# Attention: the turned block copied ahead of a tile's factors, and head 0's keys and values built in the query stage

## The diff under test

1. In attention VectorE's copy `Pt<-pTC` of group n-2 stands ahead of the factors of a tile that ended at n-1, instead of behind them.
2. Head 0's keys and values are built in stage A between rope rounds 1 and 2, in the two banks `ptr`, and ScalarE copies all 16 blocks out, into `W`. The weights for it are loaded ahead of the rope weights. Stage C starts with the scores; heads from 1 on alternate between two buffers as before. The loads of the output weights, which overwrite `W`, wait for the end of head 0, and the loads of the heads' weights are numbered anew.

```diff
--- before.py
+++ after.py
@@ -168,6 +168,8 @@
         wqd_sl = [W[:, 21504 + 2048 * i:23552 + 2048 * i] for i in range(5)]
         wr_sl = [W[:, 3072 * i:3072 * i + 3072] for i in range(2)]
         wu_sl = [W[:, 6144 + 1536 * i:7680 + 1536 * i] for i in range(4)]
+        K0, V0 = W[:, 12288:16384], W[:, 16384:20480]
+        wkg0 = W[:, 20480:21504]
         xo4 = OH[:].rearrange("p (t c k) -> p t c k", t=8, c=NDC)
         pkv = [ps(f"pkvA{i}", [128, 1024], stA) for i in range(2)]
         ptr = [ps(f"ptrA{i}", [128, 512], stA) for i in range(2)]
...
@@ -277,6 +282,8 @@
                     gps.wait_ge(a_mm, 2 * (rc - 5) + 2)
                 gps.dma_start(wqd_sl[rc % 5], wqd[rc]).then_inc(p_wqd[rc % 5], 16)
             gps.wait_ge(p_mm, 32)
+            gps.dma_start(wkg0.rearrange("p (c o) -> p c o", c=NKC),
+                          wku_r[:, :, 0:256]).then_inc(p_wkg, 16)
             load_wr(0)
             load_wr(1)
             for h in range(4):
@@ -323,6 +330,30 @@
                                   kvn[c % 2][:, rc * 128:rc * 128 + 128], ident[:])
                 ten.transpose(dst[0:64, 512:640], krn[c % 2][:], ident[:]
                               ).then_inc(p_tr, 1)
+
+            def first_head():
+
+                ten.wait_ge(p_te, 32)
+                ten.wait_ge(p_wkg, 16)
+                for k in range(16):
+                    if k >= 2:
+                        ten.wait_ge(p_ble, k - 1)
+                    dst = ptr[k % 2]
+                    for rc in range(NKC):
+                        if k < 8:
+                            mm = ten.matmul(
+                                dst[:], wkg0[:, rc * 256:rc * 256 + 128],
+                                kvc_bf[:, rc * S + k * 512:rc * S + k * 512 + 512],
+                                start=(rc == 0), stop=(rc == NKC - 1))
+                    if k >= 8:
+                        for kc in range(4 * (k - 8), 4 * (k - 7)):
+                            for rc in range(NKC):
+                                mm = ten.matmul(
+                                    dst[:, kc % 4 * 128:kc % 4 * 128 + 128],
+                                    kvc_bf[:, rc * S + kc * 128:rc * S + kc * 128 + 128],
+                                    wkg0[:, rc * 256 + 128:rc * 256 + 256],
+                                    start=(rc == 0), stop=(rc == NKC - 1))
+                    mm.then_inc(p_bld, 1)
 
             for c in range(32):
                 latents(c)
@@ -366,6 +397,8 @@
                             qc_bf[:, rc * TOK + bk * 512:rc * TOK + bk * 512 + 512],
                             start=(rc == 0), stop=(rc == NRC - 1))
                 mm.then_inc(a_ru, 1)
+                if r == 1:
+                    first_head()
             for g in range(2 * NH):
                 h, tt = g // 2, g % 2
                 if g < 4:
@@ -435,6 +468,12 @@
                 if r >= 2:
                     sca.wait_ge(a_rp, r // 2)
                 sca.activation(qpe[r % 2][:], pkv[r % 2][:], AF.Copy).then_inc(a_re, 1)
+                if r == 1:
+                    for k in range(16):
+                        sca.wait_ge(p_bld, k + 1)
+                        o = k % 8 * 512
+                        sca.activation((V0 if k >= 8 else K0)[:, o:o + 512], ptr[k % 2][:],
+                                       AF.Copy).then_inc(p_ble, 1)
 
         def a_dve():
             step = Step(vec, p_step)
@@ -536,9 +575,13 @@
         def sbC(name, shape, dt):
             return sb(name, shape, dt, stC)
 
-        KT = [sbC(f"KT{i}", [128, S], BF16) for i in range(2)]
-        VK = [sbC(f"VK{i}", [128, S], BF16) for i in range(2)]
+        KT = [K0] + [sbC(f"KT{i}", [128, S], BF16) for i in range(2)]
+        VK = [V0] + [sbC(f"VK{i}", [128, S], BF16) for i in range(2)]
         wkg = [sbC(f"wkgC{i}", [128, NKC * 256], BF16) for i in range(2)]
+
+        def buf(h):
+            return 1 + h % 2 if h else 0
+
         qn_sl = [sbC(f"qnC{i}", [128, TOK], BF16) for i in range(2)]
         qp_sl = [sbC(f"qpC{i}", [128, TOK], BF16) for i in range(2)]
         P = [sbC(f"P{i}", [128, 1024], BF16) for i in range(3)]
...
@@ -631,28 +671,28 @@
 
         def c_pool():
             def load_wkg(h):
-                if h >= 2:
-                    gps.wait_ge(c_b, side_no[h - 2, 15] + 1) if h > 2 else gps.wait_ge(c_k0, 16)
+                if h >= 3:
+                    gps.wait_ge(c_b, side_no[h - 2, 15] + 1)
                 gps.dma_start(wkg[h % 2][:].rearrange("p (c o) -> p c o", c=NKC),
                               wku_r[:, :, h * 256:(h + 1) * 256]
                               ).then_inc(c_wkg[h % 2], 16)
 
-            load_wkg(0)
             gps.dma_start(tri[:], trim).then_inc(c_msk, 16)
             for i in range(2):
                 gps.dma_start(qp_sl[i][64:128, :], qpm).then_inc(c_msk, 16)
-            load_wkg(1)
-            load_wkg(2)
+            for h in range(1, 4):
+                load_wkg(h)
+            gps.wait_ge(c_pv, NG)
             for db in range(4):
                 gps.dma_start(W[:, db * 8192:(db + 1) * 8192],
                               wo_[db]).then_inc(t_wo[db], 16)
-            for h in range(3, NH):
+            for h in range(4, NH):
                 load_wkg(h)
 
         def c_pe():
             def build(h, k, dst):
                 w = wkg[h % 2]
-                ten.wait_ge(c_wkg[h % 2], 16 * (h // 2 + 1))
+                ten.wait_ge(c_wkg[h % 2], 16 * ((h + 1) // 2))
                 if k < 8:
                     for rc in range(NKC):
                         mm = ten.matmul(
@@ -684,7 +724,7 @@
                     b = 2 * g + bk
                     dst = pS[n % 2][:, bk * 512:bk * 512 + 512]
                     keys = slice(b * 512, b * 512 + 512)
-                    ten.matmul(dst, qn_sl[h % 2][:, q], KT[h % 2][:, keys],
+                    ten.matmul(dst, qn_sl[h % 2][:, q], KT[buf(h)][:, keys],
                                start=True, stop=False)
                     mm = ten.matmul(dst, qp_sl[h % 2][:, q], kr_bf[:, keys],
                                     start=False, stop=(b != t - 1))
@@ -733,20 +773,11 @@
                     mm = ten.matmul(
                         pO[tile % 2][:, g * 128:g * 128 + 128],
                         Pt[n % 2][:, b * 128:b * 128 + 128],
-                        VK[h % 2][:, kc * 128:kc * 128 + 128],
+                        VK[buf(h)][:, kc * 128:kc * 128 + 128],
                         start=(g == 0 and b == 0),
                         stop=(g == G - 1 and b == width // 128 - 1))
                 mm.then_inc(c_pv, 1)
 
-            for k in range(8):
-                for half in range(2):
-                    m = 2 * k + half
-                    if m >= 4:
-                        ten.wait_ge(c_v0e if half else c_k0e, k - 1)
-                    dst = pS[m // 2 % 2][:, (m % 2) * 512:(m % 2) * 512 + 512]
-                    build(0, k + 8 * half, dst).then_inc(c_k0, 1)
-            ten.wait_ge(c_k0e, 8)
-            ten.wait_ge(c_v0e, 8)
             ten.wait_ge(c_msk, 48)
             for n in range(NGRP + 3):
                 if n < NGRP:
@@ -765,17 +796,13 @@
                 m = side_no[m_key]
                 sca.wait_ge(c_b, m + 1)
                 if k < 8:
-                    dst, src = KT[h % 2][:, k * 512:k * 512 + 512], pB[:]
+                    dst, src = KT[buf(h)][:, k * 512:k * 512 + 512], pB[:]
                 elif k < 16:
-                    dst, src = VK[h % 2][:, (k - 8) * 512:(k - 8) * 512 + 512], pB[:]
+                    dst, src = VK[buf(h)][:, (k - 8) * 512:(k - 8) * 512 + 512], pB[:]
                 else:
                     dst, src = OH[:, h * TOK:(h + 1) * TOK], pB[:].bitcast(BF16)
                 sca.activation(dst, src, AF.Copy).then_inc(c_be, 1)
 
-            for k in range(8):
-                sca.wait_ge(c_k0, 2 * k + 1)
-                sca.activation(KT[0][:, k * 512:k * 512 + 512],
-                               pS[k % 2][:, 0:512], AF.Copy).then_inc(c_k0e, 1)
             n_wgt = 0
             for n in range(NGRP + 3):
                 if side_job(n):
@@ -809,10 +836,6 @@
 
         def c_dve():
             step = Step(vec, c_step)
-            for k in range(8):
-                vec.wait_ge(c_k0, 2 * k + 2)
-                vec.tensor_copy(VK[0][:, k * 512:k * 512 + 512],
-                                pS[k % 2][:, 512:1024]).then_inc(c_v0e, 1)
             n_wgt = 0
             n_o1 = 0
             for n in range(NGRP + 3):
@@ -827,6 +850,11 @@
                         vec.tensor_reduce(top[:, tile % 16:tile % 16 + 1],
                                           nmx[:, tile_cols(n)], AX,
                                           ALU.min).then_inc(c_top, 1)
+                if 0 <= n - 2 < NGRP:
+                    width = groups[n - 2][4]
+                    vec.wait_ge(c_t, n - 1)
+                    vec.tensor_copy(Pt[n % 2][:, 0:width],
+                                    pT[:].bitcast(BF16)[:, 0:width]).then_inc(c_te, 1)
```

(11 more changed lines are left out.)

## What the kernel has to compute

```python
q_c = _rms_norm(x @ wq_down.T, q_norm_w)                 # rank 1536
q_nope = q_c @ wq_up.T                                   # 16 heads of 128
q_pe = _apply_rope(q_c @ wq_rope.T, cos, sin)            # 16 heads of 64
kv_c = _rms_norm(x @ wkv_down.T, kv_norm_w)              # rank 512, shared by the heads
kv_up = kv_c @ wkv_up.T                                  # per head: 128 key, 128 value columns
k_rope = _apply_rope(x @ wk_rope.T, cos, sin)            # shared by the heads
scores = einsum('bqhd,bkhd->bhqk', q, k) * scale         # causal
probs = softmax(scores)
out = einsum('bhqk,bkhd->bqhd', probs, v) @ wo.T
x = layernorm(x + out)
x = layernorm(x + mlp(x))    # x + shared + weighted routed MLP
```

## The kernel as it stood

| | us |
|---|---|
| time before, median of 3 | 2955.81 |
| the profiled execution's own time | 2956.07 |
| its span (slowest core, core 6) | 2955.0 |
| cores | 2944.9 to 2955.0 |
| TensorE matmuls busy | 2751.1 (93%) |
| VectorE busy | 1352.1 (46%) |
| ScalarE busy | 797.7 (27%) |
| last plain query matmul group begins / first build matmul / first scores | 342.35 / 428.21 / 445.16 |
| 498 to 549 us (51 us of attention): TensorE, VectorE, ScalarE busy | 46.87, 40.45, 34.21 |
| chain that ended last: TensorE, VectorE, issue, ScalarE | 76%, 12%, 6%, 4% |

### Its profile

One profiled execution on the slowest core, in us unless ns is written; L12 is line 12 of the kernel. 1 busy time (PEld: TensorE's weight loads), 2 busy tenths in 40 slices (PEclk: granted clock), 3 DMA queues, 4 the chain that ended last, 5 costly groups with the idle time before them and its releaser, 6 DMA issues.

```text
span 2955.0 us, 49116 instructions; the slowest of 8 cores (2944.9 to 2955.0 us)
## 1 busy us (share of the span) xinstructions
PE 2751.1 (93%) x18296; PEld 1494.5 (51%) x18296; DVE 1352.1 (46%) x2545; ACT 797.7 (27%) x1558; POOL 110.4 (4%) x211
## 2 busy tenths in 40 slices
PE   4999889989999999888899899999999999999997
PEld 3764346666666666544444344444444444444442
DVE  3342427777777777744388531121213121221216
ACT  2333006666666666512200000000000000000002
POOL 1100000000000000000000000000000000000000
PEclk9999999999999999999999999999999999999999
DMA  8654447000100000043455344434444444444412
GB/s 139 119 86 75 90 93 128 11 19 11 20 11 14 16 11 16 2 143 57 93 115 121 72 72 79 78 72 81 77 72 84 74 73 84 72 74 84 72 29 114
DMA packets 50083, 203.24 MB, mean 69 GB/s; under 512 B 5888, under 2 KB 18176, under 8 KB 33408
## 3 DMA queue, kind: packets, MB, share of 16 engines
q0 software_dynamic: 34752, 161.53, 31.5%
q1 hardware_dynamic: 15104, 38.57, 3.9%
HBM read 346.90 MB, written 14.68 MB: 122 GB/s over the span
## 4 chain that ended last, share of the span: by engine, by line
PE 76%; DVE 12%; issue 6%; ACT 4%; DMA 1%; DVEq 0%; SPq 0%; ACTq 0%; POOLq 0%
PE pg L1041 17%; PE pu L1041 17%; PE pd L1059 15%; PE pkvA L310 4%; DVE nmx L823 4%; PE pd L1020 3%; PE pBC L658 3%; PE pkvA L339 3%; PE pkvA L377 3%; PE pSC L687 2%; PE pSC L689 2%; PE pTC L720 2%; PE pOC L733 2%; ACT P L787 2%; DVE Pt L849 1%
## 5 line engine op out<-in xcount | busy, mean ns | idle before, releaser
L1041 PE MATMUL pg<-x1T,W 128*128 128x512 bf16 x2304 | 520.8, 379 | 1.5 <-ACT x1T L1075 1.5
L1041 PE MATMUL pu<-x1T,W 128*128 128x512 bf16 x2304 | 520.8, 379 | 0.0
L1059 PE MATMUL pd<-W,OH 128*128 128x512 bf16 x2304 | 502.1, 380 | 18.2 <-DVE cmb L1173 12.8
L1199 DVE TENSOR_TENSOR OH<-gs,pu 128x512 bf16<-128x512 bf16 x144 | 99.1, 688 | 761.6 <-PE pu L1041 761.6
L1095 ACT ACTIVATE gs<-pg 128x512 bf16<-128x512 f32 x144 | 86.0, 597 | 1280.3 <-PE pg L1041 1280.2
L823 DVE TENSOR_REDUCE nmx<-pSC 128x1 f32<-128x1024 f32 x320 | 355.9, 1112 | 52.4 <-PE pSC L689 29.0
L787 ACT ACTIVATE P<-pSC,nmx 128x1024 bf16<-128x1024 f32 x320 | 328.4, 1026 | 166.9 <-DVE nmx L823 166.6
L1059 PEld LDWEIGHTS pd<-W,OH 128*128 128x128 bf16 x2304 | 224.3, 98 | 294.6 <-issue 28.6
L1041 PEld LDWEIGHTS pg<-x1T,W 128*128 128x128 bf16 x2304 | 225.4, 98 | 273.2 <-issue 1.6
L1041 PEld LDWEIGHTS pu<-x1T,W 128*128 128x128 bf16 x2304 | 225.4, 98 | 271.9
L1181 DVE TENSOR_TENSOR xs<-xs,pd 128x512 f32<-128x512 f32 x256 | 176.0, 688 | 267.7 <-PE pd L1059 267.7
(11 more groups left out here) (165 smaller groups left out, 2053.8 us busy)
## 6 DMA issues: line engine op xcount, KB each, us to landing
W<-wgu POOLq DMA_DIRECT2D x72, 1024.0 KB, 8.3
W<-wdn POOLq DMA_DIRECT2D x36, 1024.0 KB, 8.3
W<-xz POOLq DMA_DIRECT2D x24, 512.0 KB, 6.6
W<-wo POOLq DMA_DIRECT2D x4, 2048.0 KB, 38.1
xs<-xr SPq DMA_DIRECT2D x8, 1024.0 KB, 14.4
stg<-rw SPq DMA_DIRECT2D x16, 512.0 KB, 4.9
out<-xs SPq DMA_DIRECT2D x8, 1024.0 KB, 3.9
W<-wqd POOLq DMA_DIRECT2D x12, 512.0 KB, 5.8
```

What stands on the lines that cost most here:

```text
L1041: mm = ten.matmul(bank[:], gu(gi)[:, o:o + 128], x1T[:, dc * TOK + tt * 512:dc * TOK + tt * 512 + 512], start=(dc == 0), stop=(dc == NDC - 1))
L1059: mm = ten.matmul(pd(n), OH[:, o:o + 128], wd(u)[:, ic * 512:ic * 512 + 512], start=(ic == 0), stop=(ic == 7))
```

## Forecast, written ahead of the run

The prediction took TensorE to bound attention, with VectorE nearly full at a head's short tiles. The reorder's 29 us plus the moved build's net 10 us made 39 us less, 2917 us, between 2892 and 2936 us.

## Timing with the edit

The edit saved 0.79% of the run time.

| | before | after |
|---|---|---|
| time, median (us) | 2955.75 | 2931.71 |
| ratio to before, 95% interval | | 0.9921 [0.9901, 0.994] |
| span of the profiled execution, slowest core | 2955.0 | 2928.8 |
| A. first rope matmul to first scores, median of the cores | 169.7 | 159.0 |
| B. attention: first scores to first output-projection matmul | 833.4 | 821.9 |

The kernel became 24.0 us faster, clear of the noise.

What follows compares the result with a forecast made beforehand.

Steps and rivals of the forecast that it cites:

- The build taken from the start of attention: Head 0's build moved behind rope round 1: first scores at 429 us, 16 gained, 6 us rope delay, net 10.
- The output weights, now loaded after head 0, stay hidden: Attention: the load of the output weights, now after head 0, should cost no visible time.
- The factors merely moved in front of the next maximum: Attention, four tile ends of 16 heads: 0.66 us each delays exp and transposes, 42 us less 10, 2988 us; slower 0.03.
- One or two longer tiles: Attention, tiles where TensorE is the limit afterwards: taking the factors from ahead of the copy returns part of 0.66 us.
- the forecast 1.8 us a head: Attention: estimated gain of VectorE's new order per head, 29 us over 16 heads, with 77.3 us as ceiling.
- At three places a head: Attention, where a two-group tile ended two groups earlier: factors fill VectorE's 0.55 us wait for ScalarE's output, about 1.5 us a head.
- TensorE's wait (77.3 us): Attention: TensorE's standstill before the transposes, over the stage, for VectorE's copy of the turned block; the reorder's ceiling.

## Review

### Why the direction was right and the size too large

The kernel was forecast 39 us faster and became 24 us faster (2955.75 to 2931.71 us): it stayed within 2%, as forecast, and in the range of 2892 to 2936 us, but with three fifths of the size. The main cause of the measured outcome is two gains of nearly equal size. With the new order of VectorE alone, attention took 821.8 instead of 833.4 us and the way from the first rope matmul to the first scores stayed (169.5 against 169.7). With head 0's build moved alone, the way from the first rope matmul to the first scores took 158.8 instead of 169.7 us and attention stayed at 833.7. Both together gave 821.9 and 159.0 us. Below, the 20 groups of up to 1024 keys in a head are counted 0 to 19, and a tile's factors are the small VectorE instructions that normalize it once its last group is done.

- **The build taken from the start of attention, 16 us, paid back with 6 us in the rope rounds, net 10:** right, 10.7 us measured; both terms were a little larger, 17.7 us gone from the start of attention and 6.4 us of delay, while TensorE's idle time ahead of the stage stayed (10.6 and 10.9 us). The build kept TensorE busy for 15.0 us between rope rounds 1 and 2, VectorE's second rope combination started at 311.4 instead of 305.1 us on cores whose first rope matmul came at the same time, and TensorE's last matmul of the stage ended 6.4 us later (148.2 instead of 141.8 us after the first rope matmul): the later combinations wait for the stores of those before, and so hand the delay on.
- **The output weights, now loaded after head 0, stay hidden:** right. With the build and the loads moved alone, and VectorE's order as before, attention did not lengthen (833.7 against 833.4 us).
- **The factors merely moved in front of the next maximum (the slower side, 2988 us):** did not happen. No step between maxima grew by the 0.66 us of the factors; the largest growth is 0.27 us, behind group 16.
- **One or two longer tiles, where TensorE is the limit afterwards, return part of the 0.66 us:** right. The three steps behind groups 11 to 13 became 0.34 us shorter a head, and of the forecast 1.8 us a head 0.3 were meant for this.
- **At three places a head the factors, moved behind the copy, fill VectorE's wait for ScalarE's scaled output, 1.5 us a head:** this is the step that failed. A tile's factors and another tile's sum fall into one group at groups 16 and 18 of a head and in the first group of the next, where the factors are one reciprocal of 0.15 us. On core 1, averaged over heads 1 to 14, the wait was 0.55, 0.36 and 0.93 us there before, and 0.81, 0.36 and 0.90 us after; over attention the waits for that output rose from 70.3 to 76.4 us. The forecast read the wait as empty time that the moved work could use. But the factors stood between the same maximum and the same sum before, too: exchanging them with the copy leaves VectorE's work in that interval as it was, and ScalarE sets the interval's end. At group 18 the chain of maximum, exp and scaled output up to VectorE's sum took 2.87 us before and 2.88 after; with most of the factors cut it took 2.87 again, and the wait at its end grew to 0.99 us. At group 16, the place of the 0.55 us that the forecast read, ScalarE works without a gap from the exp of group 15 to the scaled output: from group 15's maximum to the sum it is 5.09 us with either order, and the maximum of 16 that now comes earlier only lengthens the wait. What did come back near the end of a head, 0.37 us, came otherwise: in group 18 the copy no longer stood behind factors, so TensorE began the next head's scores sooner, and VectorE's wait for them vanished.

So the reorder measured 0.71 us a head where 1.8 were taken, 11.5 us over attention instead of 29. What held the tiles' ends was ScalarE's order: with its scaled output ahead of exp and not behind it, and no work added or removed, attention fell by 28.2 us more, to 793.7. In that state the two orders of VectorE differ by 5.5 us only (799.2 against 793.7), so in neither state was the reorder worth 29 us; then maximum, copy and factors fill group 18's interval with 2.40 us of VectorE's own work in either order. The two changes thus overlap by 6 us. The steps between maxima, averaged over heads 1 to 14 of cores 0 to 5, show where: with ScalarE's output behind exp the reorder took 0.37 us from the step behind group 19, with the output first nothing (1.84 us with the old order, 1.85 with the new), and behind groups 12 and 13 together it took 0.34 us in the one case and 0.20 in the other. What makes these steps smaller was not tested.

The Trainium skill, "Perfetto Trace Analysis", section "Optimization Strategy", says to take a gap of the limiting engine, find the semaphore that ends it and what will update it, and then determine how to make those dependencies start sooner or finish faster. The forecast followed TensorE's wait (77.3 us) to VectorE's copy and named VectorE's wait for ScalarE's output, but did not ask what that output stood behind. By that rule the trace agrees at the next step: the output stood behind exp, and making it start sooner took TensorE's wait for the copy from 56.5 to 30.5 us.

### What to carry to other kernels

A wait at the end of an interval is no free room for work that is already in that interval: before counting on "the moved work fills the wait", measure from the start of the piece that opens the chain to the end of the wait, on each engine, and take the longest path; at group 18, cutting the factors beside that path changed nothing (2.87 us), and shortening the path gave 0.48 us. When an engine waits for another one's small instruction, look at what stands ahead of this instruction in its own engine's order; exchanging two instructions of ScalarE was worth more here than the change studied. Work with no predecessor belongs under a stage that has idle time, but count the delay it gives to a serial chain there: 15 us of TensorE cost 6.4 us in the rope rounds.

### What the runs showed of the hardware

The stage of attention starts at the half clock, wherever the build stands. Windows of core 1, kernel after (stretch: us, busy of PE, PEld, DVE, ACT, POOL, granted clock, DMA share, GB/s), then kernel before:

```profile
432.80:436.20 3.40, 3.33 (x8) 1.20 (x9) 1.23 (x1) 0.00 (x0) 0.00 (x0) 0.50 0.71 95
436.20:440.00 3.80, 2.41 (x10) 0.81 (x9) 1.22 (x1) 3.43 (x5) 0.00 (x0) 0.94 0.01 2
```

```profile
421.00:424.20 3.20, 3.20 (x21) 2.22 (x20) 0.41 (x1) 0.60 (x1) 0.00 (x0) 0.50 0.25 32
```

TensorE had stood idle for 10.5 us in both, waiting for loads, and then worked at a granted clock of 0.50, the 1.2 GHz level. Before, this fell on the first pieces of the build, whose first four matmuls took 1.86 us where the later ones took 1.03; after, it fell on the first scores; moving the build did not remove it. The Trainium skill, "TensorE: Matmul & The Clock Gate", section "What's actually happening", gives 1.2 GHz as the default of an idle array; the trace agrees, with 0.50 in both stretches.
